# A four-layer graph network on one core: layer norm, maxima and score rows moved one step earlier, and the mean of rows without neighbours computed by a bf16 matmul

## The edit

A step now handles six items: `z` (layer norm sums, one step before `a`), `a`, `b`, `m`, `f`, and `e` (for layer 1, the scaling of its output and the add to x, one step after `f`). The maximum of the scores is taken in the step of `a`. The score row is a transpose of the projected scores; it goes to DRAM and comes back by a DMA that spreads it over the partitions, into one of two buffers. The projections of layer 1 have three buffers and are themselves the first bf16 part, without the ScalarE copy. The predicated copy and the denominator's add are gone: the mean is split into three bf16 parts in three partitions, and one matmul for each tile of rows adds it, with a 1 in the denominator's column, to rows without neighbours. For this the flags of such rows are transposed, written to DRAM and read into three partitions at the start. PSUM banks, and the order of the calls on each engine, follow. The core of the diff:

```diff
-                step((l, 2), (l, 1), (l, 0), (l - 1, B - 1) if l else None, 0)
...
+            items = [(l, b) for l in range(LAYERS) for b in range(B)] + [None] * 3
+            for k in range(LAYERS * B):
+                step(items[k + 3], items[k + 2], items[k + 1], items[k], items[k - 1] if k else None,
+                     items[k - 2] if k > 1 else None, k % 2)
...
+            def spread_s1(a):                                            # SyncE
+                n, par = att_item(*a), a[1] % 2
+                sync.wait_ge(S["s1row_done"], n)
+                sync.dma_start(s1_rows[par], s1row[:, par]).then_inc(S["s1dram_done"], 16)
+                sync.wait_ge(S["s1dram_done"], 16 * n)
+                flat = s1_rows[par].rearrange("(o t) p -> o (t p)", o=1)
+                sync.dma_start(s1bc[:, par], flat.to_broadcast([P, N])).then_inc(S["s1bc_done"], 16)
...
+                if b == 1:
+                    sync.wait_ge(S["lonet_done"], 1)
+                    sync.dma_start(lone_rows, lonet[:]).then_inc(S["lonedram_done"], 16)
+                    sync.wait_ge(S["lonedram_done"], 16)
+                    sync.wait_ge(S["zero_done"], 1)
+                    for q in PARTS:                                      # PARTS = (0, 64, 96)
+                        sync.dma_start(lone3[q:q + 1].rearrange("o t p -> o (t p)"), lone_rows.rearrange("(o t) p -> o (t p)", o=1))\
+                            .then_inc(S["lone3_in"], 16)
...
-            def step(a, b, m, f, half):                                  # GpSimd
-                rstd_A(a)
+            def step(z, a, b, m, f, e, half):
+                if e and e[0] == MEAN:
+                    add_F(e, half)
                 rstd_F(f)
-                beta_A(a)
-                add_F(f, 1 - half)
+                rstd_A(z)
+                beta_A(z)
+                if f and f[0] != MEAN:
+                    add_F(f, 1 - half)
...
             def hm_B(b, f, par):                                         # VectorE
-                if f and f[0] != MEAN:
-                    dve.wait_ge(S["filled_done"], avg_item(*f))
-                v.tensor_scalar(hm[:, par], pj[:, 1, MEANS:MEANS + D], 1.0 / N, None, ALU.mult).then_inc(S["hm_done"], 1)
+                v.tensor_scalar(mean3[:, par, 0:D], mx[:, MEANS:MEANS + D], 1.0 / N, None, ALU.mult).then_inc(S["hm_done"], 1)
+                for q, before, after in ((PARTS[1], "hm_done", "mid_done"), (PARTS[2], "mid_done", "mean3_done")):
+                    dve.wait_ge(S[before], n)
+                    part = mean3[q:P, par:par + 1, 0:D]
+                    v.tensor_tensor(part, part, upper(part), ALU.subtract).then_inc(S[after], 1)
...
-                    v.tensor_tensor(den[:], num[:, par, :, D], lone[:], ALU.add).then_inc(S["den_done"], 1)
-                    fill(f, par)
-                    dve.wait_ge(S["den_done"], n)
-                    v.reciprocal(rden[:, :, 0], den[:]).then_inc(S["rden_done"], 1)
+                    v.reciprocal(rden[:, :, 0], num[:, par, :, D]).then_inc(S["rden_done"], 1)
...
+                elif f and f[0] == MEAN:                                 # VectorE, a step of layer 1
+                    diff_F(f, other)
+                    scale_E(e, half)
+                    h_A(a, half)
+                    rest_B(b, other)
+                    low_B(b, other)
+                    rden_F(f, other)
+                    att_F(f, other)
+                    sum_A(z)
+                    cent_A(z)
+                    ovar_F(f)
+                    var_A(z)
+                    self_B(b, f, other)
+                    feat_A(a, half)
...
-            def s1_A(a):                                                 # ScalarE
+            def s1_A(a, par):
                 if a and a[0] in ATT:
-                    s.activation(s1bc[:].rearrange("p (t k n) -> p k t n", k=2, n=P),
-                                 tp[:].rearrange("p k (t n) -> p k t n", n=P), ACT.Copy).then_inc(S["s1bc_done"], 1)
+                    act.wait_ge(S["s1t_done"], att_item(*a))
+                    s.activation(s1row[:, par], s1t, ACT.Copy).then_inc(S["s1row_done"], 1)
...
-            def s1_A(a):                                                 # TensorE
-                        last = mm(tp[:, k], w1rep[a[0] // 3][q], hT[q].rearrange("p t n -> p (t n)"), start=True, stop=True)
+            def s1_A(a, par):
+                    nc.tensor.transpose(s1t, hp[:, par, :, 0], ident[:]).then_inc(S["s1t_done"], 1)
...
+            def lone_M(m, par, i):
+                if i == 0:
+                    pe.wait_ge(S["mean3_done"], avg_item(*m))
+                if i == 0 and very_first(m):
+                    pe.wait_ge(S["lone3_in"], 16 * 3)
+                k = PARTS[2] + 1
+                mm(acc[:, c, o:o + w], lone3[0:k, i], upper(mean3[0:k, par:par + 1, 0:w])[:, 0], start=False, stop=False)
...
+                if m and m[0] in ATT:                                    # TensorE, a step of an attention layer
+                    mxt_B(b, other)
+                    main_M(m, half, 0)
                     tr_A(a, half)
+                    main_M(m, half, 1)
+                    mbc_B(b, other)
+                    main_M(m, half, 2)
                     proj_A(a, b)
+                    main_M(m, half, 3)
+                    main_M(m, half, 4)
+                    s1_A(a, half)
+                    main_M(m, half, 5)
+                    main_M(m, half, 6)
+                    main_M(m, half, 7)
```

More of the change, by code:

```diff
@@ L214, in build, with run @@
         B_SELF, B_NEIGH, GAMMA, BETA, WA, BA = range(NR)
[L216 to L221, removed]
-                step((l, 2), (l, 1), (l, 0), (l - 1, B - 1) if l else None, 0)
[L223 to L229, removed]
+        def run(step):
+            items = [(l, b) for l in range(LAYERS) for b in range(B)] + [None] * 3
+            for k in range(LAYERS * B):
+                step(items[k + 3], items[k + 2], items[k + 1], items[k], items[k - 1] if k else None,
+                     items[k - 2] if k > 1 else None, k % 2)
+            step(None, None, None, None, items[LAYERS * B - 1], None, 0)
         block = ctx.enter_context(nc.Block())
@@ L260, in _ @@
                 sync.dma_start(ov[:, b:b + 1], xs[:, b:b + 1]).then_inc(S["out_done"], 16)
+            for b in range(B):
+                spread_s1((ATT0, b))
+                if b == 1:
[6 more added lines that the diff above has]
+                            .then_inc(S["lone3_in"], 16)
+                if b == 2:
+                    sync.dma_start(betas[:], w_in["L1_gnn_ln_beta"].rearrange("(o t d) -> o t d", o=1, t=1).to_broadcast([P, T, D]))\
+                        .then_inc(S["betas_in"], 16)
+            for b in range(B):
+                spread_s1((ATT3, b))
+                if b >= 4:
+                    store(b - 4)
+            for b in range(B - 4, B):
+                store(b)
             sync.wait_ge(S["out_done"], 16 * B)
@@ L456, in self_B @@
                     dve.wait_ge(S["conv_done"], f[1] + 1)
-                v.tensor_tensor(selfp[:, par], hc[:, par, :, 0:D], base[:], ALU.add)
+                v.tensor_tensor(selfp[:, par], hc[:, b[1] % 3, :, 0:D], base[:], ALU.add)
             def top_B(b, par):
@@ L588, in last_F, with masks, step @@
                     v.tensor_tensor(x[:, f[1]], dx[:, par], x[:, f[1]], ALU.add).then_inc(S["xlast_done"], 1)
-            def step(a, b, m, f, half):
+            def masks(b, par, k):
+                miss_B(b, par, k)
+                cmp_B(b, par, k)
+            def step(z, a, b, m, f, e, half):
                 other = 1 - half
                 from_chan = f and f[0] == CHAN
[L594 to L597, removed]
+                if b and b[0] in ATT and not from_chan:
+                    h_A(a, half)
+                    diag_B(b)
                     diff_F(f, other)
[L599 to L608, removed]
                     shift_B(b, other)
+                    rden_F(f, other)
                     hm_B(b, f, other)
-                    h_A(a, half)
+                    att_F(f, other)
+                    masks(b, other, 0)
                     top_B(b, other)
@@ L640, in step @@
                     low_B(b, other)
[L641 to L645, removed]
+                    sum_A(z)
+                    cent_A(z)
+                    masks(b, other, 1)
+                    var_A(z)
+                    rden_F(f, other)
+                    att_F(f, other)
+                    diff_half(m, half, 0)
+                    masks(b, other, 2)
+                    max_A(a, half)
+                    masks(b, other, 3)
+                elif from_chan:
+                    h_A(a, half)
+                    scale_E(e, half)
                     diff_F(f, other)
-                    var_A(a)
                     rden_F(f, other)
-                    if f and f[0] == CHAN:
-                        fill(f, other)
                     diag_B(b)
@@ L653, in step @@
```

(173 more changed lines are left out.)

228 lines of the change are left out of this document (97 added, 131 removed).

## What the kernel has to compute

```python
h = relu(layernorm(x)); x = x + elu(softmax(masked(leaky(s1[:, None] + s2[None, :]))) @ (h @ W0))   # layer 0, attention
h = relu(layernorm(x)); x = x + layernorm(relu(self(h) + where(deg > 0, A @ h / deg @ Wn + bn, 0)))  # layer 1, mean of neighbours
h = relu(layernorm(x)); f = softplus(k * h + b0)                                                     # layer 2, softmax by channel
x = x + einsum('bijd,bjd->bid', softmax_j(where(adj, f * wa + ba, -1e9)), f)
h = relu(layernorm(x)); x = x + relu(softmax(masked(leaky(s1[:, None] + s2[None, :]))) @ (h @ W3.T)) # layer 3, attention
```

## Baseline

| | us |
|---|---|
| median of 3 runs | 524.29 (523.53 to 529.41) |
| profiled execution, its own time / its span | 529.05 / 527.2 |
| busy in the span: PE, DVE, ACT, POOL | 456.0, 442.2, 340.8, 112.8 |
| layer 0, busy in 100 to 120 us: PE, DVE, ACT | 19.54, 19.41, 18.12 |
| layer 1, busy in 210 to 230 us: PE, DVE, ACT | 16.46, 16.73, 11.19 |
| change of layers 1 to 2, DVE busy in 230 to 250, 250 to 270, 270 to 290 us | 15.91, 13.98, 17.40 |
| layer 2, busy in 330 to 350 us: PE, DVE, ACT | 19.60, 18.32, 11.36 |
| layer 3, busy in 450 to 470 us: PE, DVE, ACT | 19.54, 18.79, 16.99 |

### One profiled run, no edit

How to read it: one execution, slowest core, us unless ns; L and a number is a source line. 1 busy time by engine, 2 the same in 40 slices (tenths; PEclk the granted TensorE clock), 3 DMA queues, 4 the chain that set the end, 5 groups by cost and what they waited for, 6 DMA issues and landing times.

```text
span 527.2 us, 21839 instructions
## 1 busy us (share of the span) xinstructions
PE 456.0 (86%) x9940; PEld 427.4 (81%) x9940; DVE 442.2 (84%) x837; ACT 340.8 (65%) x739; POOL 112.8 (21%) x95
## 2 busy tenths in 40 slices
PE   1669999999989987785886998989989799999995
PEld 1458889988889886784786998989979689988895
DVE  3698999999986687887679888889699989999882
ACT  1564889888883654465555566753777578787851
POOL 2201112122122255543321111111101202222000
PEclk9967999999998998999699798999999899999999
DMA  7600010011122222341101111101101111110112
GB/s 247 249 11 2 4 22 11 16 22 24 23 44 43 44 42 43 54 71 22 21 2 21 21 23 21 22 2 22 22 1 24 23 42 42 44 25 22 43 44 62
DMA packets 10364, 20.37 MB, mean 39 GB/s; under 512 B 2720, under 2 KB 2720, under 8 KB 9760
## 3 DMA queue, kind: packets, MB, share of 16 engines
q0 software_dynamic: 5616, 10.23, 11.3%
q1 hardware_dynamic: 3600, 4.52, 2.5%
q10 hardware_dynamic: 1056, 4.23, 2.1%
HBM read 6.65 MB, written 2.10 MB: 17 GB/s over the span
## 4 chain that ended last, share of the span: by engine, by line
DVE 35%; PE 33%; ACT 17%; issue 6%; POOL 1%; ACTq 0%; DVEq 0%; POOLq 0%
PE acc L1045 9%; PE acc L1048 8%; PE acc L1053 7%; ACT below L829 6%; PE pj L983 5%; DVE hits L440 4%; DVE hits L448 4%; DVE rden L534 4%; DVE rest L485 3%; DVE low L493 3%; ACT h L795 2%; PE tp L967 1%; DVE var L362 1%; DVE cent L355 1%; DVE lnsum L347 1%
## 5 line engine op out<-in xcount | busy, mean ns | idle before, releaser
L1045 PE MATMUL acc<-top,hits 128*128 128x65 bf16 x1024 | 193.4, 195 | 14.5 <-DVE hits L448 14.5
L1045 PE MATMUL acc<-rest,hits 128*128 128x65 bf16 x1024 | 193.2, 196 | 0.0
L1048 PE MATMUL acc<-low,hits 128*128 128x65 bf16 x1024 | 193.2, 194 | 0.0
L1048 PE MATMUL acc<-rest,hits 128*128 128x65 bf16 x1024 | 193.1, 195 | 0.0
L1048 PE MATMUL acc<-top,hits 128*128 128x65 bf16 x1024 | 193.0, 194 | 0.0
L1045 PE MATMUL acc<-low,hits 128*128 128x65 bf16 x1024 | 192.9, 194 | 0.0
L1053 PE MATMUL acc<-top,maskT 128*128 128x64 bf16 (+1 forms) x1024 | 145.7, 212 | 5.3 <-DVE low L493 5.3
L1053 PE MATMUL acc<-rest,maskT 128*128 128x64 bf16 (+1 forms) x1024 | 145.4, 212 | 0.0
L1053 PE MATMUL acc<-low,maskT 128*128 128x64 bf16 (+1 forms) x1024 | 145.2, 210 | 0.0
L829 ACT ACTIVATE below<-s1bc,hp 128x1024 int8<-128x1024 f32 x128 | 142.3, 1140 | 0.3 <-DVE smx L395 0.2
L1045 PEld LDWEIGHTS acc<-top,hits 128*128 128x128 fp8e4 x1024 | 101.3, 99 | 26.7 <-DVE hits L448 16.3
(11 more groups left out here) (142 smaller groups left out, 937.4 us busy)
## 6 DMA issues: line engine op xcount, KB each, us to landing
x<-dx POOLq DMA_DIRECT2D x31, 256.0 KB, 3.3
hits<-in_adj ACTq DMA_DIRECT2D x4, 1024.0 KB, 8.7
x<-betas POOLq DMA_DIRECT2D x8, 256.0 KB, 3.3
out_x<-x SPq DMA_DIRECT2D x8, 256.0 KB, 2.6
x<-in_x SPq DMA_DIRECT2D x1, 1536.0 KB, 14.8
x<-in_x SPq DMA_DIRECT2D x2, 256.0 KB, 2.9
betas<-in_L_gnn_ln_beta SPq DMA_DIRECT2D x1, 256.0 KB, 25.4
acol<-in_L_gnn_a ACTq DMA_DIRECT2D x4, 0.2 KB, 2.5
```

The source lines that it names most:

```text
L1045: mm(acc[:, c, o:o + V], C[:, par, j, rowt], cuts[s_][:, j, 0:V], start=(j == 0 and s_ == 0), stop=False)
L1048: last = mm(acc[:, c, o + V:o + VQ], miss[:, par, j, rowt], cuts[s_][:, j, V:VQ], start=False, stop=(j == T - 1 and s_ == 2))
```

## Forecast, written ahead of the run

Limits differ by layer: VectorE's list in attention, the norm-to-split chain in layer 1, nearly full VectorE in layer 2. 7.8 + 8 + 7.6 + 6 - 4 = 25 us gives 499 us, 8 in 10 between 484 and 515.

## Measured

Run time went up by 10.7%.

The changed kernel takes 582.4 us (median of 4 runs, 577.46 to 584.42) against 524.06 us: a ratio of 1.107, 95% interval 1.097 to 1.118. The forecast was 499 us. The profiled execution has a span of 582.6 us (527.2 before; that execution took 529.05 us, 5 us above its median, so the profiles differ by 55.4 us and not by 58). VectorE worked less, 435.2 us for 442.2, so what was added on it is waiting.

The account below looks back on a forecast made before the run.

Parts of the forecast that it names:

- an attention step is as long as VectorE's instruction list: Attention layers: VectorE, busy 19.41 of 20 us, sets the 16.0 us step; a shorter list gives 7.8 us over 16 steps.
- 0.49 was forecast: Attention step: dropping the predicated copy (0.75 us) and denominator's add (0.17), adding two subtractions, nets 0.49 us less per step.
- the strongest way to slower: Attention steps: score row's two serial DMAs, about 6.6 us, land 2 us late in 16 steps: 531 us; slower by over 1%: 0.08.
- layer 1 gains 8 us: Layer 1: earlier norm, no ScalarE copy and postponed scaling cut the 10.2 us step to 9.2, 8 us over 8 steps.
- layer 2 gains 7.6 us: Layer 2, step 15.4 us: dropping the copy for two subtractions and winning back idle time gives 7.6 us in 8 steps.
- its start 6 us: Changeover at 230 to 290 us, VectorE idle 12.7 us: sequences prepared sooner win back 6 us.
- Its own terms, 0.32 and 0.6 us in 8 steps: Layer 2, per step: 0.32 us from dropping the copy for two subtractions, 0.6 us back of 1.3 us idle.
- the start costs 4 us: Kernel start: flags of rows without neighbours take two DMAs in series, 3.3 us each, partly hidden: 4 us lost.

## Afterwards

### Why the prediction was wrong

The change made the kernel 11% slower (582.4 against 524.1 us) where 499 us was forecast, and the main cause is a ring of waits between VectorE and TensorE that the new order of calls closes in the attention steps: of the 58 us, 31 come back when it is cut on either engine. With only the broadcast of the maximum moved on TensorE, from behind two main products and the transposes to behind one main product, the kernel took 551.6 us; with only the shift by that maximum (and the split of the mean) moved back on VectorE, behind the division and the first pair of masks, 550.8 us. The steady attention step of layer 0 was 20.4 us, and 16.1 us in both. Another 9.7 us come back without a DMA that the change had moved into the second step.

- Forecast: an attention step is as long as VectorE's instruction list, so what leaves the list leaves the step. This is the step that failed. The list did get shorter, in a step of layer 0 from 15.50 to 15.24 us of work (0.26 us, where 0.49 was forecast). But that VectorE was busy 97% of a step was a property of the old order (TensorE was as busy, 15.5 of 16.0 us). In it VectorE had 4.9 us of other work between taking the maximum and the shift by it, the masked copy, the division, the scaling and a pair of masks among it, and TensorE broadcast the maximum 2.0 us after transposing it; neither waited. The new order takes the maximum before the last pair of masks of the step before, puts the shift almost at once behind the transposed maximum (0.41 us of work between), and lets TensorE run two main products and the transposes before the broadcast. VectorE then waited 4.73 us for the broadcast in a step, TensorE 3.10 us for the maximum, and the step rose by 4.4 us where 0.49 us less was forecast.
- TensorE's clock, which the forecast left out, made the ring longer, but did not close it. In the profiled step TensorE worked with matmuls 55 ns apart, at the lower of its levels (1.2 GHz), up to 113.8 us and 30 ns apart (2.4 GHz) from then on; the mean grant was 0.83. With the same order of calls and a third DMA for the score row, a step in which the higher level held throughout took 18.1 us. So about 2.1 of the 4.4 us are the ring and 2.3 the clock; both go when the ring is cut. The Trainium skill, "TensorE: Matmul & The Clock Gate", What's actually happening, says that the throttled clock is the default and that activity releases it; in the profiled step the grant fell while TensorE stood idle and rose once it was at work again, which agrees, but in the step of 18.1 us it stayed at 1.00 after the same 3.0 us of idle time. With the next maximum taken sooner the grant was 0.91 to 1.00, yet the kernel still took 575.4 us (one run), since both engines kept waiting, TensorE now for the last masks.
- Forecast as the strongest way to slower: the score row, now by two DMAs in series, lands too late, 531 us. The direction was right, the mechanism was not the one that acted. A third DMA in that path, 2.3 us to land, left the time at 582.8 us. With the broadcast sooner, the next maximum sooner, the shift later and no beta DMA, a comparison waited 1.67 us until the row landed, and the kernel took 549.4 us, 8.2 us more than with the shift alone moved and no beta DMA (541.1 us); but ScalarE's idle time ahead of comparisons grew by only 2.0 us in all, so that the row costs the 8.2 us is not shown. The steps were 16.1 us where TensorE's clock stayed at its higher level, as with the shift alone moved, and 17.6 us where it fell.
- Forecast: layer 1 gains 8 us, each step 9.2 us. Nearly right: 9.60 us a step, and the layer 7.9 us shorter.
- Forecast: layer 2 gains 7.6 us, and its start 6 us. (Its own terms, 0.32 and 0.6 us in 8 steps, give 7.4.) Its steady step fell by 0.5 us (15.4 to 14.86), but only four of the eight steps are steady. The first three took 63.4 us against 54.4, and the last 19.8 against 15.3, so the layer lost 10.8 us. Preparing a sequence sooner did not help where two layers' work meets in one in-order list: with the shift alone moved, ScalarE stood 6.52 us at layer 1's last square with layer 2's first norm behind it. This was read from the trace and not tested.
- Forecast: the start costs 4 us, for the flags of rows without neighbours. The first step took 23.2 us against 19.7, but that is luck: in it VectorE waited 4.6 us for the broadcast, TensorE 0.9 us for the flags, and with only the broadcast moved, the flags as they were, the step took 19.9 us. What was missed is the beta row, whose spreading DMA the change moved from the start into the second step. TensorE stood there for 4.7 us, and for 8.4 us with the shift moved, with no wait named. With the shift moved and a copy on GpSimd in place of this DMA the kernel took 541.1 us for 550.8, 9.7 us less.

With the shift moved and no beta DMA, 16 us of the loss (541.1 against 525.0 us) remain. By the profiles layer 2 loses 10.8 us and layer 3 5.2, at their first steps and at the last of layer 2; what it would take to win them back was not tested.

### What to carry to other kernels

An engine that is busy 97% of a step is the bound only for the order it has: before pricing a change by what leaves its list, look for each answer that it needs from another engine within the step, and count the work that stands between the question and the use of the answer on both lists. Add up the new round trip (question, the work queued ahead of it on the other engine, answer, and the work up to the next question); if it is longer than the list, it is the step. Here it was 7.3 and 13.1 us, for a list of 15.2. A small reply behind large products is the first thing to move.

### What the runs showed of the hardware that was not expected

A DMA that spreads 256 bytes over a tile of 256 KB took 16.2 us to land, against 3.5 to 5.4 us for the 512 KB score row. While it ran, no packet of the instruction queue q8 came for 15 to 18 us, where without it one came about every 5 us, and TensorE stood for 4.7 to 8.4 us with nothing that the profile names; without the DMA the standstill was gone. The Trainium skill, "DMA: Bandwidth & Descriptors", Queues, rings and completion order, says that each DMA engine takes turns between the queues that have work, and that one queue row serves the runtime's own refills; the profile shows instruction packets on two queues, most of them on q8 and some on q14, beside the hardware queue q1 that this DMA used. Taking turns would let a refill through, so what kept the packets of q8 back behind this DMA stays open.

The same order of calls can run at different grants of TensorE's clock: with the ring in place a step of layer 0 had a mean grant of 0.83 and took 20.4 us in the changed kernel, and 1.00 and 18.1 us, or 0.91 and 19.3 us, with a third DMA in the score row's path, for the same products.
